# An early-fusion layer on one core: pipeline lists placed anew, decay folded into the rows, a shorter key root, and the key-value state in 32x32 blocks

## The chip, the core and the metric

One core of a Trainium2 chip runs the whole program. The metric is device time in microseconds (us), as the median of several runs. Five engines work side by side, each through its own list of instructions in order: TensorE (PE, with its weight loads shown as PEld), VectorE (DVE), ScalarE (ACT), GpSimd (POOL) and SyncE (SP, which starts most transfers). They wait for each other by semaphores.

## The reference

Sixteen images of 196 patches and 128 text rows each make 324 tokens per image, of 128 columns.

```
tok  = layernorm(concat[patches @ W_main, left, right, up, down shifted patches @ W_s])   # 196 rows
h    = concat[tok, txt]                                                                   # 324 rows
X    = layernorm(h);  q, k = xpos(X @ Wq), xpos(X @ Wk);  v = X @ Wv                       # 8 heads of 16
k    = group_norm(k) per head;  q = silu(q)
out  = (q k^T * 0.9^(n-m) for n >= m) v;   h = h + relu(out + X)
X2   = layernorm(h);  h = h + top1_of_8_experts(X2) + gelu(X2 @ sw1.T) @ sw2.T
```

## The kernel before

**Stages.** Images go through a software pipeline; then the shared feed-forward network runs over 41 tiles of 128 tokens, and then 48 tiles of tokens sorted by expert run in a loop. An image has three row tiles of 98, 98 and 128 tokens (`TILES`, `WIDTH`).

**What sets the order.** Each engine has a hand-written function `step(n, at)`, run for n = 0 to 15; `at(lag)` lets image n - lag take part. What is left of the last images, the routing and the first tiles of the shared network stand as plain calls behind it. No scheduler moves anything; an engine that waits holds all that is behind it in its list.

**Attention without a loop over keys.** Decay is split: rows are scaled by 0.9^-n (`gamma_neg`) on one side and 0.9^n (`gamma_pos`) on the other. Within a tile `scores` gives all 8 heads, `mask` (DVE, line 1512) multiplies by a causal mask. Earlier tiles enter by a state: `states` (PE, 1055) forms k^T v over 98 rows as 128x128, `mask_state` (DVE, 1633) keeps the head blocks, and `mix` (PE, 1097) reads it with `q_t`. `mix_input` (PE, 1091) adds X by a product with a diagonal matrix of `gamma_neg`. `scores` waits for `state_masked`, since both lie in the same banks; `scores` of tiles 1 and 2 wait for the mask ahead of them.

**The key root.** Group norm needs 1/sqrt of 24 variances per row. `newton` makes it on DVE in `NEWTON` = 11 small dependent instructions (lines 1469 to 1480), of 24 columns each: a first guess from the bits in two, then three rounds of three. `key_norm` on POOL waits for the last.

**Token chain of an image.** `grid_copy`, `near_copies` (ACT) move patch results, `tokens` (PE) puts them in token order, `tok_stats`, `tok_eps` (DVE), `tok_root` (POOL, 512), `tok_offset` (DVE, 1550), `tok_apply` (ACT), `tok_gain` (POOL, 520), then `key_gain` (POOL, 556) of another image and `tok_bias` (POOL).

**Layer norms.** `ln_eps` (DVE, 1588) writes variances, `ln_root` (POOL, 542) takes the power, `ln_offset` (DVE, 1598) makes the shift, `norm_in` (ACT) writes X, `turn_xin` and `qkv` (PE) go on, `rotate` (DVE) applies xpos in two instructions per tile, and `rotated` (POOL, 503) adds the halves.

Of the kernel before, what the change touches and what calls it, by code (L numbers as in the profile page):

```python
# [7 lines left out]
I32 = mybir.dt.int32  # L8
# [40 lines left out]
    ("identity", P), ("select_same", P), ("select_neighbours", 4 * HD), ("minus_half", 2),  # L49
    ("causal", P), ("block_diag", P), ("before", P), ("ones", P), ("cos", TILES * P), ("sin", TILES * P),  # L50
    ("gamma_neg", TILES), ("gamma_pos", TILES), ("gamma_neg_diag", TILES * P), ("head_of_two", 2),
# [61 lines left out]
def build(nc, x, txt, patch_w, params, w_qkv, w13, w2, sw1, sw2, consts, out):  # L113
    ctx = ExitStack()
    with ctx:
# [63 lines left out]
        state = sb("state", [P, 2, P])  # L179
# [83 lines left out]
        state_ps = quad[:, 1, 0:2 * P]  # L263
# [10 lines left out]
        def hidden_ps(c, q):  # L274
# [13 lines left out]
            ln1_stat ln1_meanvar xin_done norm_vars ln_rstd_s shift_s k_vars newton_k v_init xt_done xt_copied  # L288
# [41 lines left out]
        NEWTON = 11  # L330
# [144 lines left out]
        def _(pool):  # L475
# [58 lines left out]
            def ln_root(a):  # L534
# [5 lines left out]
                if a > LN2_AFTER:  # L540
# [3 lines left out]
                                        ALU.pow).then_inc(s["ln_rstd_s"], 1)  # L544
# [27 lines left out]
            def step(n, at):  # L572
                if at(1, ROUNDS):
                    ln_root(n - 1)
                if at(2):
                    rotated(n - 2, 2)
                    key_centre(n - 2)
# [7 lines left out]
                if at(2):  # L585
                    key_norm(n - 2)
                    key_bias(n - 2)
                if at(1):
                    rotated(n - 1, 0)
                    rotated(n - 1, 1)  # L590
# [18 lines left out]

            rotated(14, 2)  # L610
            ln_root(15)
            key_centre(14)
            rotated(15, 0)
            key_gain(14)
# [8 lines left out]
            scatter(1)  # L623
            key_norm(15)
            key_bias(15)
            ln_root(17)
            scatter(2)
            scatter(3)
            ln_root(18)
# [51 lines left out]
        def _(act):  # L681
            q3 = qt_ps.rearrange("p (t n) -> p t n", t=TILES)

            def v_copy(i, t):
# [4 lines left out]
                if i > 1:  # L689
# [6 lines left out]
                                     ACT.Identity,  # L696
                                     scale=const("gamma_neg")[:, t:t + 1]).then_inc(s["v_done"], 1)
# [90 lines left out]
            def near_copies(i):  # L788

                square_ps = patch_ps(i).rearrange("p (i j) -> p i j", i=GRID)  # L790
                for dst, rows_to, rows_from, cols_to, cols_from, src in (
                        (64, (0, GRID), (0, GRID), (1, GRID), (0, GRID - 1), 64),
                        (96, (0, GRID), (0, GRID), (0, GRID - 1), (1, GRID), 96),
                        (0, (1, GRID), (0, GRID - 1), (0, GRID), (0, GRID), 64),
# [17 lines left out]
            def step(n, at):  # L812
                if at(3):
                    v_copy(n - 3, 2)
# [16 lines left out]
                if at(3):  # L831
                    q_heads(n - 3, 1)
                    q_heads(n - 3, 0)
                    q_plain(n - 3)
                if at(0):
# [1207 lines left out]
```

## Time and profile before

| | us |
|---|---|
| median of 3 runs | 478.73 (477.93 to 480.87) |
| the profiled execution | 479.79 |
| its span, first to last instruction | 477.7 |
| PE busy | 434.8 |
| DVE busy | 279.4 |
| POOL busy | 288.3 |
| ACT busy | 234.7 |

The profile is of one execution. Busy time of PE holds the modelled end of each product, so that a PE shown as busy can be waiting. Shares over the span mix three stages: the images (to about 270 us), the shared network (to about 332 us) and the expert loop (to about 467 us).

### The profile page before, as it was taken

Reading aid. Unit: us, or ns where it says so; the run is one execution under the profiler, and the core shown is the slowest. Engines: PE = TensorE matmul, PEld = TensorE weight load, DVE = VectorE, ACT = ScalarE, POOL = GpSimd, SP = SyncE. Lnnn points to the kernel's source line nnn. Section 1 sums busy time; section 2 is a strip of 40 time slices with the busy share of each in tenths; the row PEclk is TensorE's granted clock in tenths of the full one; section 3 lists DMA queues with packets and bytes.
Section 4 is the critical chain, followed back from the end, with each engine's and each line's share of the span. In section 5 each row is a group of like instructions: output and inputs, shape, how many; then the busy total and the mean of one; then the engine's idle time right before and its main releaser. Section 6 shows DMA issues by size and latency. Waiting matters only on the chain.

```text
span 477.7 us, 12531 instructions
## 1 busy us (share of the span) xinstructions
PE 434.8 (91%) x3774; PEld 353.4 (74%) x3775; DVE 279.4 (58%) x953; ACT 234.7 (49%) x564; POOL 288.3 (60%) x327
## 2 busy tenths in 40 slices
PE   3579999999999989998799999999999999999991
PEld 3446667777776767765566677668999999999990
DVE  1257999999999999999964560011333333333330
ACT  2455576777776668775844633432333233323320
POOL 4356656575666657566452557750677777776771
PEclk9777999999999999999979999999999999999997
DMA  8941002323312232111101237623678888887830
GB/s 310 362 144 52 15 15 75 95 78 102 103 39 79 75 95 80 52 29 52 52 13 39 85 97 243 192 83 91 206 244 256 258 248 269 243 275 243 257 114 0
DMA packets 48498, 64.01 MB, mean 134 GB/s; under 512 B 6278, under 2 KB 37512, under 8 KB 48322
## 3 DMA queue, kind: packets, MB, share of 16 engines
q1 hardware_dynamic: 43778, 54.57, 37.7%
q0 software_dynamic: 4384, 8.06, 5.3%
q10 hardware_dynamic: 288, 0.77, 0.5%
q8 instruction: 26, 0.43, 0.4%
q14 instruction: 22, 0.18, 0.1%
HBM read 49.42 MB, written 12.27 MB: 129 GB/s over the span
## 4 chain that ended last, share of the span: by engine, by line
PE 60%; DVE 12%; ACT 9%; issue 5%; POOL 1%; POOLq 0%; ACTq 0%; DVEq 0%
PE bank L1398 9%; PE quad L1415 9%; PE bank L1228 8%; PE quad L1217 6%; PE quad L1405 4%; PE bank L1405 4%; PE quad L1074 4%; ACT near_sb L796 4%; DVE work L1512 3%; PE bank L1091 2%; PE bank L1030 2%; PE bank L1102 2%; DVE square L1475 2%; DVE rot_b L1499 2%; PE bank L1000 2%
## 5 line engine op out<-in xcount | busy, mean ns | idle before, releaser
L657 POOL DMA_INDIRECT out<-work,token_buf x48 | 49.0, 1021 | 22.0 <-issue 19.2
L648 POOL DMA_INDIRECT work<-base_rows,token_buf x48 | 49.1, 1023 | 17.2 <-issue 16.0
L987 PE MATMUL bank<-x_sb,patch_w_sb 128*128 128x196 f32 x180 | 49.3, 377 | 5.9 <-DMA patch_w_sb<-in_patch_w 5.9
L1512 DVE TENSOR_TENSOR work<-quad,const_sb 98x784 f32<-98x784 f32 (+1 forms) x48 | 50.3, 1048 | 6.6 <-PE quad L1074 4.7
L1415 PE MATMUL quad<-w_sb,x_sb 128*128 x384 | 50.8, 275 | 0.0
L1398 PE MATMUL bank<-row_t,w_sb 128*128 128x128 f32 x384 | 50.8, 275 | 0.0
L604 POOL DMA_INDIRECT sorted_rows<-packed,slot_of x41 | 40.1, 977 | 14.9 <-issue 11.9
L1415 PEld LDWEIGHTS quad<-w_sb,x_sb 128*128 128x128 f32 x384 | 46.7, 192 | 0.2 <-issue 0.2
L945 ACT ACTIVATE row_t<-bank 128x128 f32<-128x128 f32 x48 | 13.3, 278 | 68.0 <-PE bank L1385 68.0
L1398 PEld LDWEIGHTS bank<-row_t,w_sb 128*128 128x128 f32 x384 | 46.7, 192 | 0.0
L1030 PE MATMUL bank<-qkv_w_sb,xin_t 128*128 128x384 f32 x96 | 43.0, 531 | 3.7 <-ACT xin_t L774 2.8
L741 ACT ACTIVATE token_buf<-rows,shift,rstd 128x128 f32<-128x128 f32 x96 | 40.3, 485 | 10.2 <-DVE shift L1598 10.2
L987 PEld LDWEIGHTS bank<-x_sb,patch_w_sb 128*128 128x128 f32 x180 | 32.8, 212 | 14.4 <-DMA patch_w_sb<-in_patch_w 5.6
L952 ACT ACTIVATE x_sb<-bank 128x512 f32<-128x512 f32 x48 | 28.7, 597 | 26.3 <-PE bank L1398 26.3
L503 POOL TENSOR_TENSOR qk<-rot_a,rot_b 128x256 f32<-128x256 f32 x48 | 34.4, 729 | 8.3 <-DVE rot_b L1499 8.3
L542 POOL TENSOR_TENSOR rstd<-var_sb,const_sb 128x6 f32<-128x6 f32 x19 | 25.4, 1339 | 22.8 <-DVE var_sb L1588 22.5
L1913 DVE TENSOR_TENSOR x_sb<-x_sb,bank 128x512 f32<-128x512 f32 x24 | 16.5, 687 | 37.9 <-PE bank L1405 33.0
L1913 DVE TENSOR_TENSOR x_sb<-x_sb,quad 128x512 f32<-128x512 f32 x24 | 16.5, 688 | 37.6 <-PE quad L1405 37.6
L1217 PE MATMUL quad<-normed_t_all,sw_sb 128*128 128x512 f32 (+1 forms) x80 | 34.5, 562 | 0.1
L1814 DVE TENSOR_TENSOR rows<-bank,rows 128x512 f32<-128x512 f32 (+1 forms) x11 | 7.2, 651 | 43.5 <-PE bank L1228 43.0
L1074 PE MATMUL quad<-work,k_t 32*98 32x196 f32 (+1 forms) x384 | 30.7, 388 | 1.8 <-DVE state L1633 1.3
L705 ACT ACTIVATE mix_t<-bank 128x98 f32<-128x98 f32 (+1 forms) x48 | 12.5, 260 | 40.0 <-PE bank L1102 39.5
(153 smaller groups left out, 987.3 us busy)
## 6 DMA issues: line engine op xcount, KB each, us to landing
w_sb<-in_w SPq DMA_DIRECT2D x48, 512.0 KB
x_sb<-in_x SPq DMA_DIRECT2D x15, 588.0 KB, 4.4
token_buf<-sorted_rows SPq DMA_DIRECT2D x48, 66.0 KB
rows<-base_rows SPq DMA_DIRECT2D x10, 256.0 KB, 4.3
base_rows<-rows SPq DMA_DIRECT2D x10, 256.0 KB, 4.0
w_sb<-in_w SPq DMA_DIRECT2D x1, 2048.0 KB, 8.9
base_rows<-rows SPq DMA_DIRECT2D x16, 98.0 KB
base_rows<-rows SPq DMA_DIRECT2D x16, 64.0 KB
```

What stands on the lines that cost most here:

```text
L604: nc.gpsimd.indirect_dma_start(out=sorted_rows, out_offset=bass.IndirectOffsetOnAxis(ap=slot_of[0:w, k:k + 1].bitcast(U32), axis=0), in_=p ...
L648: nc.gpsimd.indirect_dma_start(out=base_c[:, off % 4, :], out_offset=None, in_=base_rows, in_offset=bass.IndirectOffsetOnAxis(ap=id_of(off ...
L657: nc.gpsimd.indirect_dma_start(out=out_rows, out_offset=bass.IndirectOffsetOnAxis(ap=id_of(off), axis=0), in_=fin_c[:, off % 4, :], in_off ...
L741: ins = nc.scalar.activation(dst[:, t, :], rows[:, i * TILES + t, :], ACT.Identity, bias=shift[:, k, t:t + 1], scale=rstd[:, k * TILES + t ...
L987: mm = nc.tensor.matmul(patch_ps(i), patch_w_sb[:, k, :], x_sb[:, i % 3, k, :], start=(k == 0), stop=(k == KC - 1))
L1030: nc.tensor.matmul(qkv_ps, xin_t[:, t, :], qkv_w_sb[:, :], start=True, stop=True).then_inc(s["qkv_done"], 1)
L1074: mm = nc.tensor.matmul(score_ps(t)[:, r, :, :], k_t[rows_of, t, 0:w], q_two[rows_of, t, :, 0:w], start=True, stop=True)
L1217: nc.tensor.matmul(hidden_ps(c, q)[:, 0:n], sw1_sb[:, q * P:(q + 1) * P], normed_t_all[:, c * GROUP * P:c * GROUP * P + n], start=True, st ...
L1228: mm = nc.tensor.matmul(shared_ps[c % 2][0:w, at:at + P], gelu_sb[c % 2][:, q, at:at + w], sw2_sb[:, q, :], start=(q == 0), stop=(q == IC ...
L1398: mm = nc.tensor.matmul(silu_ps[b][:, c * P:(c + 1) * P], w13_sb[:, w, c * P:(c + 1) * P], row_t[:, b, :], start=True, stop=True)
L1415: mm = nc.tensor.matmul(down_ps[b], gated[:, b, c * P:(c + 1) * P], w2_sb[:, bass.ds(e * INNER + c * P, P)], start=(c == 0), stop=(c == IC ...
L1512: nc.vector.tensor_tensor(probs[0:w, t % 2, :, 0:w].rearrange("p (r e) n -> p r e n", e=2), score_ps(t), const("causal")[0:w, 0:w].unsquee ...
```

## The change

- **Decay in the rows.** `ln_root` gets a second POOL instruction that multiplies the first three of the six roots by `gamma_neg`, so X leaves `norm_in` already scaled; the cos and sin tables take `gamma_pos` in return, `v_copy` no longer scales, and `mix_input` becomes a transpose against the identity.
- **Tokens.** The patch weights are ordered so that `tokens` needs no selection: its two 128-wide products become transposes.
- **Key root.** 8 instructions in place of 11.
- **State.** 128x64 in place of 128x256: `states` makes, for each of its three products, four of 32 output rows and 32 columns; `mix` reads with four 32x32 blocks in four row groups; `mask_state` works on 64 columns.
- **Lists.** Every `step` and every list behind it is written in another order.

```diff
@@ newton
-        NEWTON = 11
+        NEWTON = 8
-                        ins = nc.vector.tensor_scalar(bits, v.bitcast(I32), 1, None, ALU.logical_shift_right)
-                    elif k == 1:
-                        ins = nc.vector.tensor_scalar(bits, bits, -1.0, float(0x5f3759df), ALU.mult, ALU.add)
-                    elif k % 3 == 2:
+                        ins = nc.vector.tensor_scalar(y.bitcast(I32), v.bitcast(I32), -0.5, float(0x5f3759df),
+                                                      ALU.mult, ALU.add)
+                    elif k == 1 or k == 5:
                         ins = nc.vector.tensor_tensor(y2, y, y, ALU.mult)
...
+                    elif k == 2:
+                        ins = nc.vector.tensor_tensor(y2, y2, v, ALU.mult)
+                    elif k == 3:
+                        ins = nc.vector.scalar_tensor_tensor(out=y2, in0=y2, scalar=-10.0 / 3.0, in1=y2,
+                                                             op0=ALU.add, op1=ALU.mult)
...
@@ ln_root
-                                        ALU.pow).then_inc(s["ln_rstd_s"], 1)
+                                        ALU.pow).then_inc(s["ln_root_s"], 1)
+                pool.wait_ge(s["ln_root_s"], a + 1)
+                nc.gpsimd.tensor_tensor(rstd[:, 0:TILES], rstd[:, 0:TILES], const("gamma_neg"),
+                                        ALU.mult).then_inc(s["ln_rstd_s"], 1)
@@ v_copy
-                                     ACT.Identity,
-                                     scale=const("gamma_neg")[:, t:t + 1]).then_inc(s["v_done"], 1)
+                                     ACT.Copy).then_inc(s["v_done"], 1)
@@ tokens
-                    nc.tensor.matmul(tok_ps(i)[0:HALF, t, :], grid_sb[:, i % 2, at:at + HALF],
-                                     const("select_same"), start=True, stop=False)
+                    nc.tensor.matmul(tok_ps(i)[0:HALF, t, :], grid_sb[:, i % 2, at:at + HALF], ident,
+                                     start=True, stop=False, is_transpose=True)
@@ states
-                        mm = nc.tensor.matmul(state_ps[:, n * P:(n + 1) * P],
-                                              qk[0:HALF, i % 2, 1, t, :], v_of(i, t, HALF),
-                                              start=(t == 0), stop=(t == n))
+                        for r in range(4):
+                            rows_of = slice(32 * r, 32 * r + 32)
+                            mm = nc.tensor.matmul(state_ps[rows_of, n * 2 * HD:(n + 1) * 2 * HD],
+                                                  qk[0:HALF, i % 2, 1, t, rows_of], v_of(i, t, HALF)[:, r, :, :],
+                                                  start=(t == 0), stop=(t == n))
@@ mix_input
-                nc.tensor.matmul(mix_ps[:, 0:w], xin[0:w, i % 3, t, :], diag, start=True, stop=False)
+                nc.tensor.matmul(mix_ps[:, 0:w], xin[0:w, i % 3, t, :], ident[0:w, 0:w],
+                                 start=True, stop=False, is_transpose=True)
@@ mix
-                    nc.tensor.matmul(mix_ps[:, 0:w], state[:, t - 1, :], q_t[:, t, 0:w],
-                                     start=False, stop=False)
+                    for r in range(4):
+                        rows_of = slice(32 * r, 32 * r + 32)
+                        nc.tensor.matmul(mix_ps[rows_of, 0:w], state[rows_of, t - 1, :], q_t[rows_of, t, 0:w],
+                                         start=False, stop=False)
@@ mask_state
-                                        const("block_diag").unsqueeze(1).broadcast_to([P, 2, P]),
+                                        const("block_diag").unsqueeze(1).broadcast_to([P, 2, 2 * HD]),
@@ ACT step, end of the list
+                if at(2):
+                    v_copy(n - 2, 2)
+                if at(5):
+                    normed_copy(n - 5)
                 if at(0):
                     grid_copy(n)
...
@@ ACT, behind the steps
-            gelu(0, 0)
             mix_copy(13, 2)
...
             key_square(15)
+            gelu(0, 0)
+            gelu(0, 1)
```

DVE, once per image, the key root (lines 1469 to 1480 before, 1483 to 1501 after) with what stands between its steps: 1550 and 1570 are `tok_offset`, 1496/1499 and 1516/1519 `rotate`, 1522 and 1542 `residual`, 1512 and 1532 `mask`. Before, the first seven steps of eleven:

```order
L1469 TENSOR_SCALAR guess<-var_sb 128x24
L1550 SCALAR_TENSOR_TENSOR tok_shift<-meanvar,tok_rstd 98x2
L1471 TENSOR_SCALAR guess<-guess 128x24
L1473 TENSOR_TENSOR square<-guess 128x24
L1475 SCALAR_TENSOR_TENSOR square<-square,var_sb 128x24
L1480 SCALAR_TENSOR_TENSOR guess<-square,guess 128x24
L1473 TENSOR_TENSOR square<-guess 128x24
L1496 TENSOR_TENSOR rot_a<-bank,const_sb 128x256
L1499 TENSOR_TENSOR rot_b<-bank,const_sb 128x256
L1475 SCALAR_TENSOR_TENSOR square<-square,var_sb 128x24
L1522 SCALAR_TENSOR_TENSOR rows<-bank,const_sb,rows 98x128
L1512 TENSOR_TENSOR work<-quad,const_sb 128x1024
```

After, the first seven steps of eight (the eighth, line 1501, follows at once):

```order
L1483 TENSOR_SCALAR guess<-var_sb 128x24
L1570 SCALAR_TENSOR_TENSOR tok_shift<-meanvar,tok_rstd 98x2
L1486 TENSOR_TENSOR square<-guess 128x24
L1488 TENSOR_TENSOR square<-square,var_sb 128x24
L1490 SCALAR_TENSOR_TENSOR square<-square 128x24
L1542 SCALAR_TENSOR_TENSOR rows<-bank,const_sb,rows 98x128
L1493 SCALAR_TENSOR_TENSOR guess<-square,guess 128x24
L1516 TENSOR_TENSOR rot_a<-bank,const_sb 128x256
L1519 TENSOR_TENSOR rot_b<-bank,const_sb 128x256
L1486 TENSOR_TENSOR square<-guess 128x24
L1532 TENSOR_TENSOR work<-quad,const_sb 128x1024
L1496 SCALAR_TENSOR_TENSOR square<-square,var_sb 128x24
```

`residual` moved in among the steps, the rotation stands one step earlier in the list, and the mask of the third tile now comes ahead of the last two steps.

DVE, once per image, from the state to the layer-norm shift (1633 and 1653 `mask_state`, 1588 and 1608 `ln_eps`, 1598 and 1618 `ln_offset`, 1606 and 1626 `key_sum`). Before:

```order
L1588 TENSOR_SCALAR var_sb<-meanvar 128x6
L1633 TENSOR_TENSOR state<-quad,const_sb 128x256
L1496 TENSOR_TENSOR rot_a<-bank,const_sb 128x256
L1499 TENSOR_TENSOR rot_b<-bank,const_sb 128x256
L1512 TENSOR_TENSOR work<-quad,const_sb 98x8x98
L1598 SCALAR_TENSOR_TENSOR shift<-meanvar,rstd 128x6
L1606 TENSOR_REDUCE gn_sum<-qk 128x24
```

After:

```order
L1516 TENSOR_TENSOR rot_a<-bank,const_sb 128x256
L1519 TENSOR_TENSOR rot_b<-bank,const_sb 128x256
L1653 TENSOR_TENSOR state<-quad,const_sb 128x64
L1467 BN_AGGR meanvar<-stats 128x2 x3
L1608 TENSOR_SCALAR var_sb<-meanvar 128x6
L1532 TENSOR_TENSOR work<-quad,const_sb 98x8x98
L1626 TENSOR_REDUCE gn_sum<-qk 128x24
L1618 SCALAR_TENSOR_TENSOR shift<-meanvar,rstd 128x6
```

The third rotation moved ahead of `mask_state` and `ln_eps`, so less stands between `ln_eps` and `ln_offset`; the moments of the second norm (1467) now come behind `mask_state`.

POOL, once per image, around `ln_root` (542; 546 is its new second instruction, 550 and 553 `key_centre`). Before:

```order
L503 TENSOR_TENSOR qk<-rot_a,rot_b 128x2x128 x2
L542 TENSOR_TENSOR rstd<-var_sb,const_sb 128x6
L503 TENSOR_TENSOR qk<-rot_a,rot_b 128x2x128
L550 TENSOR_TENSOR k_cent<-qk,gn_mean 128x384
L512 TENSOR_TENSOR tok_rstd<-tok_var,const_sb 98x2
L520 TENSOR_TENSOR tok_scaled<-tok_norm,par_sb 98x256
```

After:

```order
L503 TENSOR_TENSOR qk<-rot_a,rot_b 128x2x128 x3
L542 TENSOR_TENSOR rstd<-var_sb,const_sb 128x6
L546 TENSOR_TENSOR rstd<-rstd,const_sb 128x3
L553 TENSOR_TENSOR k_cent<-qk,gn_mean 128x384
L512 TENSOR_TENSOR tok_rstd<-tok_var,const_sb 98x2
L520 TENSOR_TENSOR tok_scaled<-tok_norm,par_sb 98x256
```

All three `rotated` of an image now stand together ahead of `ln_root`, which takes two instructions.

## Rows read from the trace of the kernel before

**Rows 1.** Windows: PE, PEld, DVE, ACT, POOL busy (instructions), PEclk, DMA, GB/s.
```profile
120.00:140.00 20.00, 19.30 (x183) 14.57 (x184) 18.69 (x74) 14.37 (x39) 13.05 (x17) 1.00 0.24 67
...
234.00:238.00 4.00, 2.73 (x18) 2.06 (x18) 3.83 (x12) 3.26 (x7) 2.90 (x4) 1.00 0.45 125
242.00:246.00 4.00, 4.00 (x11) 2.02 (x8) 3.76 (x20) 1.50 (x2) 2.53 (x2) 0.50 0.00 0
```

**Rows 2.** Chain of waits, order of time: start, us, engine, tile, line.
```profile
65.80 1.13 DVE work L1512
...
218.23 1.13 DVE work L1512
```

**Rows 3.** Groups on DVE, 60 to 220 us: busy, mean ns | idle before.
```profile
L1475 DVE SCALAR_TENSOR_TENSOR square<-square,var_sb 128x24 f32<-128x24 f32 x36 | 12.5, 347 | 0.8
...
L1522 DVE SCALAR_TENSOR_TENSOR rows<-bank,const_sb,rows 98x128 f32<-98x128 f32 x23 | 7.9, 342 | 0.0
...
L1633 DVE TENSOR_TENSOR state<-quad,const_sb 128x256 f32<-128x256 f32 x11 | 4.7, 424 | 0.0
```

**Rows 4.** Timeline, DVE and POOL, one key root: start, us, engine, line.
```profile
131.82 0.16 DVE L1550 SCALAR_TENSOR_TENSOR tok_shift<-meanvar,tok_rstd 98x2 f32<-98x2 f32 x1
131.91 0.18 DVE L1471 TENSOR_SCALAR guess<-guess 128x24 int32<-128x24 int32 x1
...
132.13 0.18 DVE L1473 TENSOR_TENSOR square<-guess 128x24 f32<-128x24 f32 x1
...
132.78 0.18 DVE L1473 TENSOR_TENSOR square<-guess 128x24 f32<-128x24 f32 x1
...
132.90 0.64 POOL L520 TENSOR_TENSOR tok_scaled<-tok_norm,par_sb 98x256 f32<-98x256 f32 x1 [1.12 <-ACT tok_norm L808]
...
133.50 0.86 POOL L556 TENSOR_TENSOR k_cent<-k_cent,par_sb 128x384 f32<-128x384 f32 x1
...
133.67 0.73 DVE L1475 SCALAR_TENSOR_TENSOR square<-square,var_sb 128x24 f32<-128x24 f32 x1
```

**Rows 5.** Timeline, DVE and POOL, a later image.
```profile
174.36 0.64 POOL L520 TENSOR_TENSOR tok_scaled<-tok_norm,par_sb 98x256 f32<-98x256 f32 x1 [1.12 <-ACT tok_norm L808]
...
174.51 1.35 DVE L1473 TENSOR_TENSOR square<-guess 128x24 f32<-128x24 f32 x1
...
174.96 0.86 POOL L556 TENSOR_TENSOR k_cent<-k_cent,par_sb 128x384 f32<-128x384 f32 x1
```

**Rows 6.** Timeline, DVE and POOL, from masked state to layer-norm shift.
```profile
126.33 0.42 DVE L1633 TENSOR_TENSOR state<-quad,const_sb 128x256 f32<-128x256 f32 x1
...
126.47 1.34 POOL L542 TENSOR_TENSOR rstd<-var_sb,const_sb 128x6 f32<-128x6 f32 x1 [0.40 <-DVE var_sb L1588]
...
127.55 0.98 DVE L1512 TENSOR_TENSOR work<-quad,const_sb 98x784 f32<-98x784 f32 x1
...
128.44 0.15 DVE L1598 SCALAR_TENSOR_TENSOR shift<-meanvar,rstd 128x6 f32<-128x6 f32 x1
```

**Rows 7.** Groups on POOL, 60 to 220 us.
```profile
L556 POOL TENSOR_TENSOR k_cent<-k_cent,par_sb 128x384 f32<-128x384 f32 x12 | 10.3, 862 | 0.0
...
L520 POOL TENSOR_TENSOR tok_scaled<-tok_norm,par_sb 98x256 f32<-98x256 f32 x12 | 7.7, 640 | 13.4 <-ACT tok_norm L808 13.4
```

**Rows 8.** Timeline, PE and PEld: an input add, a turn, states, small weight loads.
```profile
131.68 0.46 PE L1091 MATMUL bank<-const_sb,token_buf 98*128 98x98 f32 x2
...
131.98 0.27 PE L1117 MATMUL bank<-const_sb,mix_t 128*98 128x128 f32 x1
...
125.14 0.83 PE L1055 MATMUL quad<-v_pad,qk 98*128 98x128 f32 x6
...
174.51 0.33 PEld L1102 LDWEIGHTS bank<-work,v_pad 98*32 98x32 f32 x16
```

**Rows 9.** Groups on ACT, whole span: one table load.
```profile
L865 ACT ACT_TABLE_LOAD x3 | 3.8, 1283 | 0.1
```

**Rows 10.** Timeline, POOL, end of the shared part: [idle before <- releaser].
```profile
331.71 0.53 POOL L665 MEMSET work<- 128x512 f32 x1 [13.36 <-PE bank L1228]
```

More of the change, by code:

```diff
@@ L812, in step @@
             def step(n, at):
+                if at(1):
+                    near_copies(n - 1)
+                if at(2):
+                    norm_in(n - 2)
                 if at(3):
-                    v_copy(n - 3, 2)
+                    key_square(n - 3)
                 if at(4):
@@ L1147, in step @@
             def step(n, at):
+                if at(1):
+                    tokens(n - 1)
+                if at(4):
+                    mix(n - 4, 0)
+                if at(2):
+                    turn_xin(n - 2)
                 if at(4):
@@ L1331, in _ @@
             mix(15, 2)
+            hidden(1, 0)
+            turn_back(15, 2)
+            shared(0, 3)
             hidden(1, 1)
-            turn_back(15, 2)
             hidden(1, 2)
+            turn_normed(14)
             hidden(1, 3)
-            turn_normed(14)
             hidden(2, 0)
-            hidden(2, 1)
-            shared(1, 0)
             gates(14)
             turn_normed(15)
-            hidden(2, 2)
+            hidden(2, 1)
             gates(15)
+            shared(1, 0)
             shared(1, 1)
@@ L1347, in _ @@
             count(1)
+            hidden(2, 2)
             rank(1)
@@ L1701, in step @@
                     newton(n - 2, 0, 1)
+                if at(0):
+                    tok_offset(n)
+                if at(2):
+                    newton(n - 2, 1, 4)
+                if at(3):
+                    residual(n - 3, 0)
+                if at(2):
+                    newton(n - 2, 4, 5)
+                if at(1):
+                    rotate(n - 1, 0)
+                if at(2):
+                    newton(n - 2, 5, 6)
+                if at(3):
+                    mask(n - 3, 2)
+                if at(2):
+                    newton(n - 2, 6, 8)
+                if at(1):
+                    rotate(n - 1, 1)
+                if at(3):
+                    residual(n - 3, 1)
+                if at(0):
+                    ln1_stats(n)
+                if at(3):
+                    residual(n - 3, 2)
+                if at(0):
+                    ln1_moments(n)
+                if at(3):
+                    ln2_stats(n - 3)
+                if at(1):
+                    rotate(n - 1, 2)
+                if at(2):
+                    mask_state(n - 2)
+                if at(3):
+                    ln2_moments(n - 3)
+                if at(0, ROUNDS):
+                    ln_eps(n)
             nc.vector.memset(warm[:, :], 0.0).then_inc(s["warm_made"], 1)
@@ L1815, in add_base @@
                                         ALU.add).then_inc(s["base_done"], 1)
-            tok_offset(15)
-            newton(13, 1, 6)
-            rotate(14, 0)
-            newton(13, 6, 7)
-            residual(12, 0)
-            mask(12, 2)
-            newton(13, 7, 11)
-            rotate(14, 1)
-            residual(12, 1)
-            ln1_stats(15)
-            residual(12, 2)
-            ln1_moments(15)
-            ln2_stats(12)
-            rotate(14, 2)
-            ln2_moments(12)
-            mask_state(13)
-            ln_eps(15)
             key_sum(14)
             mask(13, 0)
+            take_logits(11)
+            key_mean(14)
             ln_offset(15)
-            key_mean(14)
-            take_logits(11)
+            choose(0, 0, SOME)
             mask(13, 1)
@@ L1881, in _ @@
             ln_eps(17)
+            mask(15, 0)
             mask(15, 1)
+            ln_offset(17)
+            residual(15, 0)
             mask(15, 2)
-            residual(15, 0)
-            ln_offset(17)
             residual(15, 1)
```

304 lines of the change are left out of this document (127 added, 177 removed).

## Prediction

> **What bounds the kernel now.** First the chain of waits. It shows the third tile's mask on DVE once per image, eleven images apart at 65.80 and 218.23 us [rows 2]: 152.43 / 11 = 13.86 us per image. Behind the images the chain is PE alone, product after product, through the shared network and the expert loop; POOL, which scatters the sorted rows meanwhile, had been idle 13.36 us when the shared part ended [rows 10]. So whatever makes the image part shorter shifts all behind it, and nothing behind it changes.
>
> Next, which engine sets 13.86 us. Between 120 and 140 us DVE is busy 18.69 of 20 us over 74 instructions, and PE shows 19.30 [rows 1]. PE's figure holds modelled ends: an input add shows 0.46 us for two passes, yet the next product starts 0.30 us after it [rows 8]. DVE's is real: its groups have almost no idle time ahead of them (0.8 us over 36 steps of the root, none ahead of residual and mask_state) [rows 3]. DVE is the bound in this stretch, PE and ACT follow it.
>
> A part of DVE's time is not work. A root step takes 0.18 us [rows 4], but the group of line 1475 has a mean of 0.347 [rows 3], because the step after the rotation takes 0.73: it starts at 133.67, while POOL runs key_gain from 133.50 for 0.86, and ends with it at 134.40 [rows 4]. In a later image a step that started 0.15 us into tok_gain was held 1.35 us, not to tok_gain's end at 175.00 but to key_gain's at 175.82 [rows 5]. Such steps read two operands in SBUF. Rotations, masks and residuals read one in PSUM; the residual group shows no such mean [rows 3].
>
> **The change part by part, per image.** The base is DVE's round of 13.86 us.
>
> *Root.* A step that needs the one just ahead of it starts 0.22 after that one (131.91 to 132.13), one whose input is long done about 0.1 after (131.82 to 131.91) [rows 4]. Before: 11 steps, 7 of them directly behind the step they need: 7 x 0.22 + 4 x 0.1 = 1.94. After: 8 steps, 3 so: 3 x 0.22 + 5 x 0.1 = 1.16. Gain 0.78.
>
> *mask_state.* 0.42 for 256 columns, and 0.98 for a mask of 784 [rows 6]: 0.56 / 528 = 1.06 ns a column, so 192 columns less give 0.20.
>
> *Order.* key_sum and key_mean, and the first norm's statistics and moments, stood in direct pairs and now have other work between: 2 x 0.12 = 0.24 (0 to 0.3).
>
> *The hold that goes.* (0.347 - 0.18) x 3 steps = 0.50 per image. This step now stands behind the mask, when key_gain and tok_bias are over.
>
> *A hold that comes.* Count from the start of tok_offset. tok_gain starts 1.08 later (131.82 to 132.90) [rows 4]; its chain through ACT is not changed. key_gain starts 0.60 behind it (174.36 to 174.96) [rows 5] and ends at 1.08 + 0.60 + 0.86 = 2.54. In the new list steps 1 to 3 follow tok_offset to 0.64, the residual takes to about 0.9 (mean 0.34 less the overlap of neighbours, [rows 3]), the next step starts there, 0.1 to 0.2 ahead of tok_gain and free, two rotations follow (0.89 from step to step less 0.22 = 0.67, from 132.78 to 133.67 [rows 4]), and the sixth step starts at about 1.66, still inside tok_gain, which ends at 1.72. By the image of [rows 5] it is held to 2.57 with everything behind it. A free step would have been done by 1.82: 0.75 lost. Its ends are 0 (let in between the two POOL instructions) and 1.4 (the step ahead of the rotations is caught as well).
>
> The Trainium skill (SBUF — State Buffer, Who interferes with whom) says that a VectorE instruction with two SBUF inputs contends with a GpSimd instruction that reads SBUF, and that whoever issues first has the shared port pair "for the whole instruction" while the other blocks. The first half agrees with the 0.73 us row. By the second, a step that meets tok_gain is let in at tok_gain's end and this loss is 0; the 1.35 us row ran on through the next instruction. The sum goes by the row; what the rule would make of the time is the first rival.
>
> *ln_root.* From ln_eps to ln_offset two rotations, mask_state and a mask stood between (126.39 to 128.44, POOL done at 126.47 + 1.34 = 127.81: 0.63 spare) [rows 6]. Now a mask and key_sum stand there: 0.9 + 0.5 = 1.4 us. POOL needs 0.08 + 1.34 and the new multiplication. For its price, 256 columns take 0.640 and 384 take 0.862 [rows 7], which leaves 0.20 for an instruction with next to no columns, and 0.1 between the two. That is 1.7 against 1.4 on DVE: a wait of 0.26 (0 to 0.5). Queued behind ln_offset on DVE: take_logits, key_mean and two masks.
>
> *Waits that stay.* mask of tile 0 comes 0.80 after mask_state's end, through scores on PE (126.75 to 127.55) [rows 6]; the new list has 0.7 of moments and variances there, so 0.1 is waited, as about 0.2 was. On ACT v_copy of the third tile now stands ahead of grid_copy and near_copies, and tokens on PE behind those: 0.1 for tok_stats. Together no change.
>
> Sum: -0.78 - 0.20 - 0.24 - 0.50 + 0.75 + 0.26 = -0.71, so 13.15 us per image.
>
> *PE.* An input add in two passes takes 0.30, in one 0.15; three per image and two products of tokens give 5 x 0.15 = 0.75 back [rows 8]. Six passes of states took 0.83 and become 24 small ones: sixteen small weight loads take 0.33 [rows 8], so 0.5, between 0.2 and 0.83. The state reads lie ahead of a wait for the mask. All this is hidden: PE is waiting for DVE at those places, and what is late next is DVE's list itself. Were PE the bound, the round would fall by about 1.1 and not 0.71. v_copy without a scale is worth nothing while ACT waits for the rotations.
>
> *Images in a round.* From the first mask of a third tile, one round ahead of 65.80, to 218.23: 12 x 0.71 = 8.5 us.
>
> *The last three images.* Two more such rounds, 1.4. Between gelu and silu ACT loads a table of 1.28 us three times for gelu [rows 9] and twice for silu; the new list needs two and one, so 2 x 1.28 less, and ACT idles at one of the two: 1.3. Sum 2.7; from -3 (the calls behind the steps are all placed anew, and a badly placed one costs a wait of one image's mask, 1 to 3 us) to +7 (2.6 + 1.4 and most of the 4 us that the clock cost there). Start of the program: as before, its transfers and first image are not touched but for a smaller table of constants.
>
> Together 8.5 + 2.7 = 11.2 us on the profiled execution: 479.79 - 11.2 = 468.6. That execution lies 1.06 above the median, so the median comes to **467.5 us**.
>
> **The rivals.**
> 1. *The port is let go at tok_gain's end.* The loss of 0.75 is 0, the round 12.4 us: 478.73 - 12 x 1.46 - 2.7 = 458.5. For it: key_gain and tok_bias also follow directly, and in [rows 4] the step came in between them. Against it: the 1.35 us row at just this pair. It is also the rule of the SBUF page.
> 2. *Both steps are caught.* If tok_offset comes 0.2 us earlier against the residual (turn_back of tile 0 now stands behind qkv on PE), the step ahead of the rotations falls into tok_gain and waits to 2.57; all behind it moves by another 0.7. Round 13.85, so only the last images gain: 478.73 - 2.7 = 476.
> 3. *ACT becomes what is waited for.* v_copy of the third tile holds grid_copy and near_copies until the third rotation; if that makes tokens 0.5 late, the round is 13.65: 478.73 - 2.5 - 2.7 = 473.5.
> 4. *Slower: PE falls to its lower clock among the images.* After four microseconds with PE busy 2.73 of 4 (234 to 238), the granted clock went to 0.50 (1.2 instead of 2.4 GHz) for 242 to 246, and PE showed 4.00 of 4 for it [rows 1]: eight microseconds of half speed cost about 4 us. A PE with 1.1 us less work per image has longer gaps. Once in every second image would be 6 x 4 = 24: 467.5 + 24 = 491. It decides from four such falls on, 16 us, which outweigh the 11.2. Against it: with 19.30 of 20 shown busy and 1.1 of each 13.2 us gone PE stays far above 2.73 of 4.
>
> **How the numbers follow.** Forecast 0.45 (its own range 462 to 472), rival 1 0.17, rival 2 0.18, rival 3 0.12, rival 4 0.08. The range 457 to 479 takes in rivals 1 to 3 and the bounds of the last images, and leaves out rival 4 and the far end of rival 1. A difference of 1%, 4.8 us, is about what a measurement of this kernel can tell from none. Faster than 473.9: forecast, rival 1, half of rival 3 and a few of rival 2, 0.72. Slower than 483.5: rival 4, 0.08. Within: 0.20.
>
> **What the changed profile would show.** Third-tile masks 13.1 to 13.2 us apart; the fifth and sixth root steps, one of them near 1 us long beside tok_gain and key_gain; line 1653 near 0.23 us; line 1618 waiting some 0.2 us for line 546; the new POOL instruction near 0.2; PE's clock at 1.00 between 60 and 220. The forecast is wrong if DVE shows long idle times ahead of masks or tok_stats, if the masks stay 13.8 apart with a held step, or if the distance from the last mask of a third tile to the expert loop grows by more than 3 us.

## The result

The changed kernel takes 474.05 us (median of 4 runs, 471.68 to 475.40) against 478.33 of the kernel before (476.77 to 480.87): a ratio of 0.989, 95% interval 0.986 to 0.992. Faster by 1.1%, where 467.5 (2.3%) was forecast. The profiled execution took 474.09, span 472.2 where that of before had 477.7: 5.5 us less (the medians differ by 4.3, since the profiled execution of before lay 1.5 above its median).

Where these 5.5 us are is read from the marks that [rows 2] used, the third tile's masks. Timeline of DVE, changed kernel (start, duration, engine, line):

```profile
65.56 1.21 DVE L1532 TENSOR_TENSOR work<-quad,const_sb 128x1024 f32<-128x1024 f32 x1
...
143.88 1.21 DVE L1532 TENSOR_TENSOR work<-quad,const_sb 128x1024 f32<-128x1024 f32 x1
...
158.21 1.21 DVE L1532 TENSOR_TENSOR work<-quad,const_sb 128x1024 f32<-128x1024 f32 x1
...
172.77 1.21 DVE L1532 TENSOR_TENSOR work<-quad,const_sb 128x1024 f32<-128x1024 f32 x1
...
212.19 1.21 DVE L1532 TENSOR_TENSOR work<-quad,const_sb 128x1024 f32<-128x1024 f32 x1
```

Eight of the twelve rounds last 13.00 to 13.15 us, as the one ahead of 143.88; the first lasts 13.66 (a held root step, shown below) and a late one 13.38 (13.15 was forecast). Two in the middle last 14.33 and 14.56, 2.8 us too long together. Windows of 2 us there, and one two rounds earlier (PE, PEld, DVE, ACT, POOL busy, then PEclk, DMA share, GB/s):

```profile
124.00:126.00 2.00, 1.29 (x16) 0.87 (x15) 1.96 (x6) 1.78 (x6) 1.48 (x3) 1.00 0.86 216
...
148.00:150.00 2.00, 2.00 (x42) 1.34 (x40) 1.66 (x9) 1.89 (x6) 1.64 (x3) 1.00 0.48 91
150.00:152.00 2.00, 1.29 (x16) 0.87 (x16) 1.97 (x6) 1.78 (x5) 1.48 (x3) 1.00 0.81 275
152.00:154.00 2.00, 2.00 (x29) 1.32 (x27) 1.86 (x7) 1.54 (x5) 0.97 (x2) 0.65 0.64 195
154.00:156.00 2.00, 2.00 (x11) 1.04 (x12) 0.95 (x6) 1.30 (x3) 0.88 (x2) 0.50 0.05 11
156.00:158.00 2.00, 2.00 (x27) 0.91 (x25) 0.93 (x4) 0.00 (x0) 1.49 (x3) 0.50 0.00 0
158.00:160.00 2.00, 2.00 (x17) 1.61 (x9) 1.69 (x5) 1.56 (x5) 0.19 (x1) 0.65 0.00 0
```

PE is busy 1.29 of 2 us, then its granted clock drops to 0.50 (1.2 of 2.4 GHz) until 159. Two rounds earlier PE is busy the same 1.29 and its clock stays at 1.00, so that figure alone does not bring the fall. Before, the profile has no such fall among the images: its clock fell behind 238 [rows 1]. It is not this one execution alone: the mean granted clock of the changed kernel's four executions is 0.946 to 0.956, and of all executions of the kernel before that the experiments were compared with 0.968 to 0.983.

Behind the mask at 212.19 nothing was gained: from there to the end 260.0 us, before 259.5 (477.7 less 218.15). The window rows and the PE timeline say why (before it the idle time, behind the arrow who ended it):

```profile
224.00:228.00 4.00, 4.00 (x40) 1.87 (x43) 3.04 (x11) 0.66 (x3) 1.50 (x2) 0.57 0.11 27
...
232.00:236.00 4.00, 2.13 (x19) 1.79 (x20) 3.63 (x13) 2.26 (x4) 1.96 (x3) 0.81 0.02 5
236.00:240.00 4.00, 4.00 (x28) 1.73 (x28) 2.51 (x10) 1.29 (x3) 1.88 (x3) 0.50 0.01 2
```

```profile
221.91 0.33 PE L1025 MATMUL bank<-const_sb,token_buf 128*128 128x128 f32 x1 [1.17 <-ACT token_buf L747]
...
235.55 1.22 PE L1229 MATMUL bank<-normed_t_all,sw_sb 128*128 128x512 f32 x1 [1.87 <-DVE slot_of L1805]
```

The clock falls twice instead of once, each time behind a wait of PE that the new lists brought: for the layer norm of image 15, and of hidden(0,1) (line 1229) for the slots of the first batch. Not each such wait is followed by a fall: the kernel before waits 1.01 at 215.69 for X of image 14, and its clock stays at 1.00.

So: 0.1 ahead of the first mask, 12 rounds 5.8 (8.6 without the fall), -0.5 behind.

Inside one round, the changed kernel's DVE and POOL (answers to [rows 4 to 6]):

```profile
109.63 0.21 DVE L1653 TENSOR_TENSOR state<-quad,const_sb 128x64 f32<-128x64 f32 x1
...
110.16 0.39 DVE L1608 TENSOR_SCALAR var_sb<-meanvar 128x6 f32<-128x6 f32 x1
...
111.69 0.54 DVE L1626 TENSOR_REDUCE gn_sum<-qk 128x24 f32<-128x384 f32 x1
112.27 0.17 DVE L1618 SCALAR_TENSOR_TENSOR shift<-meanvar,rstd 128x6 f32<-128x6 f32 x1
...
116.36 0.18 DVE L1493 SCALAR_TENSOR_TENSOR guess<-square,guess 128x24 f32<-128x24 f32 x1
...
117.12 0.78 DVE L1486 TENSOR_TENSOR square<-guess 128x24 f32<-128x24 f32 x1
```

```profile
109.80 0.73 POOL L503 TENSOR_TENSOR qk<-rot_a,rot_b 128x256 f32<-128x256 f32 x1 [0.25 <-DVE rot_b L1519]
...
112.05 0.19 POOL L546 TENSOR_TENSOR rstd<-rstd,const_sb 128x3 f32<-128x3 f32 x1
...
116.37 0.67 POOL L520 TENSOR_TENSOR tok_scaled<-tok_norm,par_sb 98x256 f32<-98x256 f32 x1 [1.11 <-ACT tok_norm L814]
117.00 0.86 POOL L559 TENSOR_TENSOR k_cent<-k_cent,par_sb 128x384 f32<-128x384 f32 x1
```

The sixth root step is held as forecast, by key_gain, for 0.60 (0.78 less 0.18). The fifth starts 0.01 us ahead of tok_gain and goes free. The new multiplication ends at 112.24, and ln_offset starts 0.58 behind key_sum (111.69 to 112.27); in e13 an instruction that does not need the root stands there and starts 0.46 behind it. So about 0.12 is waited, and not 0.26.

In the first of the twelve rounds the residual waits 0.17 for PE, the fifth step starts 0.08 us into tok_gain and is held 1.42:

```profile
63.47 1.42 DVE L1493 SCALAR_TENSOR_TENSOR guess<-square,guess 128x24 f32<-128x24 f32 x1
```

```profile
63.39 0.64 POOL L520 TENSOR_TENSOR tok_scaled<-tok_norm,par_sb 98x256 f32<-98x256 f32 x1 [1.11 <-ACT tok_norm L814]
63.98 0.86 POOL L559 TENSOR_TENSOR k_cent<-k_cent,par_sb 128x384 f32<-128x384 f32 x1
64.80 0.63 POOL L529 TENSOR_TENSOR rows<-tok_scaled,par_sb 98x256 f32<-98x256 f32 x1
```

It ends at 64.89, with key_gain (64.84), and is not held through tok_bias (line 529, to 65.43), though that follows key_gain as directly as key_gain follows tok_gain.

### The profile page after: what moved, and what is told of

Read it like the earlier page. It is cut to its first block and busy times, and to the rows that moved or that the text cites. A ratio compares the mean times of both kernels' runs of the same rounds, so it can differ in the third digit from the quotient of the medians.

```text
span 472.2 us, 13300 instructions
## 1 busy us (share of the span) xinstructions
PE 427.0 (90%) x4174; PEld 331.8 (70%) x4175; DVE 267.7 (57%) x905; ACT 229.9 (49%) x562; POOL 292.1 (62%) x346
## 5 line engine op out<-in xcount | busy, mean ns | idle before, releaser
L607 POOL DMA_INDIRECT sorted_rows<-packed,slot_of x41 | 40.0, 976 | 16.0 <-issue 12.4
L952 ACT ACTIVATE row_t<-bank 128x128 f32<-128x128 f32 x48 | 13.3, 278 | 68.0 <-PE bank L1400 68.0
L503 POOL TENSOR_TENSOR qk<-rot_a,rot_b 128x256 f32<-128x256 f32 x48 | 34.3, 727 | 13.4 <-DVE rot_b L1519 13.4
```

Source lines behind the costliest of these rows:

```text
L503: nc.gpsimd.tensor_tensor(qk[:, i % 2, :, t, :], rot_a[:, rot_buf(i, t), :, :], rot_b[:, rot_buf(i, t), :, :], ALU.add).then_inc(s["qk_don ...
L607: nc.gpsimd.indirect_dma_start(out=sorted_rows, out_offset=bass.IndirectOffsetOnAxis(ap=slot_of[0:w, k:k + 1].bitcast(U32), axis=0), in_=p ...
```

## The experiments

The theory that the result suggests (A): the round is DVE's sum as forecast, and what is missing went to PE, by falls of its clock and by new waits behind the images. Its rivals: PE's own work bounds the round, or the falls have nothing to do with the change. Ratios are to the kernel before on the same chip, five rounds, with 95% intervals; e2 has none, since its executions lie 9 us apart. "Round" is the usual distance of third-tile masks in the profile (changed kernel: 13.04).

| run | median us | ratio | round |
|---|---|---|---|
| e1 two-pass products | 486.58 | 1.014 (1.011 to 1.018) | 14.28 |
| e2 gates twice | 480.68 | none | 13.05 to 13.2 |
| e3 mask first | 470.79 | 0.983 (0.980 to 0.986) | 12.96 |
| e4 old lists | 479.82 | 1.002 (1.000 to 1.004) | 13.59 |
| e5 root ahead | 468.51 | 0.977 (0.975 to 0.980) | 12.96 |
| e6 e5 + two-pass | 476.43 | 0.995 (0.992 to 0.998) | 13.63 |
| e7 tail | 472.63 | 0.985 (0.981 to 0.989) | 13.04 |
| e8 root of eleven | 481.31 | 1.004 (1.002 to 1.006) | 13.70 |
| e9 e5 + e7 | 468.05 | 0.974 (0.971 to 0.978) | 12.96 |
| e10 before + root of eight | 475.63 | 0.992 (0.989 to 0.995) | 13.4 to 13.7 |
| e11 state wide | 471.96 | 0.987 (0.983 to 0.991) | 13.09 |
| e12 patch late | 516.15 | 1.076 (1.073 to 1.079) | 16.8 to 17.3 |
| e13 logits early | 476.00 | 0.994 (0.992 to 0.996) | 13.0 to 13.3, two of 13.7 |
| e14 e5 + logits late | 471.64 | 0.985 (0.982 to 0.989) | 13.0 |

**e1, two-pass products.** In `tokens` and `mix_input`:

```diff
-                                     start=True, stop=False, is_transpose=True)
+                                     start=True, stop=False)
```

> The changed kernel with the input add and the two token products as ordinary products again (two passes on PE instead of one), about 0.75 us more PE work per image, lists unchanged. Theory A (the changed lists leave PE too idle, its clock falls once among the images and more often behind them): no stretch below 1.00 between 60 and 215 us, all masks of a third tile 13.0 to 13.1 us apart, about 2.8 us less than the changed kernel, 471.3. Theory B (PE is the next bound right behind DVE): every round grows by 0.2 to 0.75, 476 to 483. Theory C (the fall of the clock at 152 us has nothing to do with PE's work): it stays as often as before, time within 0.7 of the changed kernel.

Clock 1.00 from 50 to 235 us, as theory A had it, yet the rounds are 14.28, which no theory had. The DVE and POOL rows of one round:

```profile
122.25 0.35 DVE L1542 SCALAR_TENSOR_TENSOR rows<-bank,const_sb,rows 98x128 f32<-98x128 f32 x1 [0.18 <-PE bank L1128]
122.51 1.40 DVE L1493 SCALAR_TENSOR_TENSOR guess<-square,guess 128x24 f32<-128x24 f32 x1
123.84 0.41 DVE L1516 TENSOR_TENSOR rot_a<-bank,const_sb 128x256 f32<-128x256 f32 x1
```

```profile
122.42 0.64 POOL L520 TENSOR_TENSOR tok_scaled<-tok_norm,par_sb 98x256 f32<-98x256 f32 x1 [1.11 <-ACT tok_norm L814]
123.02 0.86 POOL L559 TENSOR_TENSOR k_cent<-k_cent,par_sb 128x384 f32<-128x384 f32 x1
```

The residual waits 0.18 us for PE, so the fifth step starts 0.09 us into tok_gain instead of just ahead of it, and is held 1.40 us, through tok_gain and key_gain. That is rival 2 of the prediction, in every round, set off by a small delay: 1.22 of the 1.24 us.

**e2, gates twice.** In `gates`:

```diff
-                for k in range(first, packed_until(i)):
+                for k in 2 * list(range(first, packed_until(i))):
```

> The changed kernel with the gate products of each image issued twice (0.4 to 0.8 us more on PE, just where PE waits 0.3 to 0.56 us for the mask of tile 0). Theory A: the gap is filled, the clock stays at 1.00 between 60 and 215 us, 471 to 472. Theory B: the second set runs past the end of the mask and makes the scores late, rounds longer by 0.1 to 0.4, 475 to 479. Theory C: fall as often as before, 474.

Inconclusive: the executions lie between 473.2 and 482.4. The profile still has a fall among the images (at 128 us), so filling the wait for the mask alone does not prevent it. It comes 0.7 us behind a wait of PE of 0.30 for the logits (127.30).

**e3, mask first.** DVE's list:

```diff
-                if at(2):
-                    newton(n - 2, 5, 6)
                 if at(3):
                     mask(n - 3, 2)
                 if at(2):
-                    newton(n - 2, 6, 8)
+                    newton(n - 2, 5, 8)
```

> The changed kernel with the sixth root step (held 0.78 us beside key_gain) moved behind the mask of the third tile, with the last two steps. Theory A (DVE's list is the sum that bounds the round): the step takes 0.18, the round falls from 13.04 to about 12.5, 12 rounds give 6.5, and PE is less idle per round so that the clock falls less: 465 to 468. Rival (PE is next): the round stops near 12.8, where PE's 0.5 us of waiting is used up: 470 to 472. Rival (a wait takes its place: key_norm on POOL is late): round 13.0, 474.

The hold is gone, but the round gains 0.08 and not 0.55. DVE now waits instead: 0.29 for turn_back of the third tile and 0.32 for the scores of the first. 12.96 is the next limit, between the two rivals. The profile has one fall among the images, at 74, one round behind a fifth step held for 1.41 (62.88).

**e4, old lists.** The changed functions in the lists of before, `newton` called for 0 to 1, 1 to 5, 5 to 6 and 6 to 8.

> The changed operations (eight root steps, state blocks, decay in the rows, one-pass transposes) in the lists of the kernel before; of the root steps three fewer stand ahead of and behind the rotation. Theory A (the lists matter little in a round, the shorter root and the narrow masked state carry it): round 13.0 to 13.2, time 471 to 475 as the clock lets it, near the changed kernel. Rival (the lists carry it): the step behind the rotation is held by key_gain for 0.7 or more and mask_state meets a late root, round 13.4 to 13.7, 475 to 478.

The rival held in the round, 13.59; the time is 1.8 above its range, with a fall of the clock from 210 to 221. The sixth step takes 0.86 beside key_gain there too, and PE waits up to 0.8 for the neighbour copies and 0.7 for the logits. With the old lists the new operations are worth 0.2 us a round and nothing in the time, with the new ones 0.75 (before, rounds of 13.70 and 13.88 take turns; the 13.86 of the prediction is a mean with the one round of 14.64 in which [rows 5] was held).

**e5, root ahead.** e3 and, in the same list:

```diff
-                    newton(n - 2, 1, 4)
+                    newton(n - 2, 1, 5)
                 if at(3):
                     residual(n - 3, 0)
-                if at(2):
-                    newton(n - 2, 4, 5)
```

> The changed kernel with no root step left inside tok_gain and key_gain: the fifth step comes ahead of the residual, the last three behind the third tile's mask. Theory A (PE's list, with its wait for the mask of tile 0, is the next bound): rounds of 12.9 to 13.0 as with the mask moved alone, though DVE has 0.6 us less held time than in the changed kernel; 469 to 472. Rival (DVE's sum bounds the round): 12.4 to 12.5, 464 to 466.

Theory A in the round: 12.96 again, and no step is held. The time is 0.5 below its range; the profile has no fall between 60 and 215 us.

**e6, e5 with two-pass products.**

> The kernel with no root step inside tok_gain and key_gain, with the input add and the token products as ordinary products again (two passes, 0.75 us more PE work per image). Two-pass products alone had made the round 14.28, with the fifth root step held 1.40 us. Theory A (that was the hold, set off by a late residual, and PE bounds the rest): rounds 13.4 to 13.7, 477 to 480, no step held. Rival (PE's own work gave the 1.24 us): rounds 14.2, 486. Rival (DVE bounds the round and PE's 0.75 is hidden): rounds 13.0, 471.

Theory A in the round, 13.63, and no 1.40 us row; the time is just below its range. Above 12.96 the round follows PE: 0.75 us more on PE, by the prediction's price, is 0.67 more in the round.

**e7, tail.** Behind the images' lists, on DVE and on PE:

```diff
-            slots(0)
             take_logits(12)
             mask(14, 0)
+            slots(0)
...
-            hidden(0, 1)
             mix_input(14, 0)
             scores(14, 1)
             mix(14, 0)
+            hidden(0, 1)
```

> The changed kernel with two calls moved behind the images' lists: DVE forms the slots of the first batch behind the first mask of image 14 instead of ahead of it, and PE's hidden(0,1), which waits for those slots, stands behind mix(14,0) instead of ahead of scores(14,1). Theory A (that new wait, 1.87 us of idle PE, and the fall of the clock behind it ate the gain of the last images): the wait is gone or under 0.7, one fall of the clock less behind 230 us, 470.5 to 472.5. Rival (PE's work behind the images sets the end and the wait only moves): within 0.7 of 474.

The 1.87 us wait became two of 0.86 and 0.79, so most of it moved. From the mask of image 12 to the end it is 257.3 instead of 260.0, with one fall fewer behind 220. But the fall that is missing is the one at 224, ahead of the moved calls, though PE waits 1.17 for image 15 here too (223.13). So the 2.7 us are not shown to come from the two calls. The median gains half of that, inside the interval, and the fall among the images is still there (at 168). Runs of this one kernel sort by clock: mean 0.954 took 475.0 and 475.3, 0.962 to 0.968 took 469.0 to 472.7.

**e8, root of eleven.** The old `newton` in the new list:

```diff
-                    newton(n - 2, 6, 8)
+                    newton(n - 2, 6, 11)
```

> The changed kernel with the old root of eleven steps: the three more steps stand with the last two behind the third tile's mask, each directly behind the one that it needs. Theory A (DVE's sum bounds the round, root term 0.78): 3 x 0.22 = 0.66 more, rounds 13.7, 482. Rival (DVE and PE wait for each other and half of a shorter root is hidden): rounds 13.3 to 13.4, 477 to 479. Rival (PE alone bounds the round): 13.05, 474.

Theory A to the hundredth: 13.70. The profile has two falls among the images, at 74 and 104.

**e9, e5 and e7 together.**

> The kernel with no root step inside tok_gain and key_gain, together with the two calls moved behind the images' lists. If both gains hold together: 468.5 less about 1.5, 467. Rival (the end of the images is set by PE's work and the clock, whatever the order of two calls): 468.5.

468.05, between the two forecasts and 0.3% below e5 by the ratios, whose intervals overlap. It is the fastest version run. From the mask of image 12 to the end its profile takes 259.05, that of e5 259.24, and both have two falls there: without a difference in the clock the two calls are worth 0.2.

**e10, the kernel before with the root of eight alone.**

> The kernel before with nothing but the root of eight steps (one fewer ahead of the rotation, two fewer behind the mask). By the prediction's price (0.66 to 0.78 less on DVE): rounds 13.1 to 13.2, 470 to 472. Theory A (in the old lists DVE then waits elsewhere, for PE, ACT and the step held by key_gain): rounds 13.5 to 13.7, 476 to 479.

Theory A in the round, the time just below its range: the step behind the rotation is again held (0.76), and three steps fewer give about 0.2 of the 0.66 us.

**e11, state wide.** The state as 128x256, six full products, one product per state read.

> The changed kernel with the state as 128x256 again (six products of full width, one product per state read, masked state 256 columns wide). Theory A (mask_state stands on the path, 0.20): rounds 13.25, 476 to 477. Rival (hidden in the wait for the scores behind it): 13.05, 474. Rival (PE's fewer small products make up for it): 12.9 to 13.0, 473.

The masked state takes 0.42 again and `states` on PE 0.83, but the round grows by 0.05 only, and the time can't be told from the changed kernel's (0.987 against 0.989). ln_eps behind it shows why:

```profile
122.59 0.42 DVE L1649 TENSOR_TENSOR state<-quad,const_sb 128x256 f32<-128x256 f32 x1
...
123.33 0.17 DVE L1604 TENSOR_SCALAR var_sb<-meanvar 128x6 f32<-128x6 f32 x1
```

0.17 here, 0.39 in the changed kernel, where it starts inside the third `rotated` and ends with it (110.53). So far as these rows tell, the 0.2 us saved is waited there.

**e12, patch late.** e5, and on PE:

```diff
-                if at(0):
-                    patches(n, 5)
                 if at(3):
                     scores(n - 3, 0)
                 if at(5):
                     gates(n - 5)
+                if at(0):
+                    patches(n, 5)
```

> The kernel with no root step inside tok_gain and key_gain, with the last patch product of an image moved behind the gate products, into the 0.3 to 0.56 us that PE waits there for the mask of tile 0. Theory A (12.96 is PE's floor: its work and this wait): rounds 12.6 to 12.75, 464.5 to 466.5. Rival (the grid copy and the neighbour copies on ACT then come late for the token products): rounds 13.0 to 13.3, 469 to 473.

The rival, over ten times its price. The token products wait 1.09 us for the neighbour copies, and the clock falls in every round:

```profile
132.22 0.32 PE L1007 MATMUL bank<-const_sb,grid_sb 128*98 128x128 f32 x1 [1.09 <-ACT near_sb L802]
```

```profile
129.00:131.00 2.00, 1.72 (x17) 1.12 (x16) 1.80 (x6) 0.91 (x3) 1.47 (x3) 1.00 0.91 270
131.00:133.00 2.00, 0.91 (x12) 0.72 (x15) 0.77 (x2) 1.95 (x6) 0.78 (x1) 0.98 0.69 205
133.00:135.00 2.00, 2.00 (x23) 1.39 (x23) 1.79 (x10) 1.52 (x5) 0.70 (x1) 0.50 0.00 0
135.00:137.00 2.00, 2.00 (x11) 0.82 (x6) 0.67 (x4) 0.83 (x3) 1.09 (x2) 0.50 0.04 8
137.00:139.00 2.00, 2.00 (x27) 0.88 (x25) 1.33 (x4) 0.01 (x1) 0.96 (x2) 0.50 0.00 0
```

**e13, logits early.** The changed kernel, and on DVE:

```diff
+                if at(5):
+                    take_logits(n - 5)
                 if at(1, ROUNDS):
                     ln_offset(n - 1)
-                if at(5):
-                    take_logits(n - 5)
```

> The changed kernel with one DVE instruction moved by one place: take_logits ahead of ln_offset, so that it no longer waits behind the layer-norm root on POOL and PE's 0.17 us wait for it behind the 0.33 to 0.56 us wait for the mask goes. Theory A (the changed kernel's rounds stand at the edge at which PE's clock falls, and this second wait tips some): rounds 13.0 as before, no fall between 60 and 215 us in most executions, 471 to 472. Rival (the falls come by chance or from elsewhere): time and mean clock as the changed kernel's, 473 to 475.

Neither. Rounds without a fall are 13.0 to 13.3, and two are 13.7, because the fifth step there starts 0.05 and 0.08 us behind tok_gain's start and is held through both POOL instructions:

```profile
117.73 1.45 DVE L1493 SCALAR_TENSOR_TENSOR guess<-square,guess 128x24 f32<-128x24 f32 x1
```

```profile
117.68 0.64 POOL L520 TENSOR_TENSOR tok_scaled<-tok_norm,par_sb 98x256 f32<-98x256 f32 x1 [1.11 <-ACT tok_norm L814]
118.27 0.86 POOL L559 TENSOR_TENSOR k_cent<-k_cent,par_sb 128x384 f32<-128x384 f32 x1
```

In the other rounds without a fall the step starts up to 0.02 behind tok_gain's start and goes free (0.17 to 0.18). Four falls of the clock stand among its images, at 61, 129, 157 and 184, though the wait for the logits is gone; the last three begin 1.5 to 2.1 us behind a wait of 0.55 to 0.56 for the mask. So that second wait is not needed for a fall.

**e14, logits late.** e5, and on DVE:

```diff
-                if at(5):
-                    take_logits(n - 5)
                 if at(2):
                     key_mean(n - 2)
+                if at(5):
+                    take_logits(n - 5)
```

> The kernel with no root step inside tok_gain and key_gain (468.5), with take_logits behind key_mean, one place later: PE gets a second wait of 0.05 to 0.15 us behind its wait for the mask, DVE's work is the same. Theory A (the second wait tips the clock): falls of 2.9 us among the images in many executions, 470 to 474, rounds without a fall 12.95 to 13.05. Rival (such a wait matters only by its own length): 468.5 to 469.5, no fall.

Theory A. The same two products on PE, the scores and the input add that needs the logits out of its bank, e5 first, then e14:

```profile
110.53 0.59 PE L1083 MATMUL quad<-work,k_t 32*98 32x196 f32 x8 [0.33 <-DVE work L1532]
111.22 0.30 PE L1099 MATMUL bank<-const_sb,token_buf 98*128 98x98 f32 x1
```

```profile
111.44 0.59 PE L1083 MATMUL quad<-work,k_t 32*98 32x196 f32 x8 [0.33 <-DVE work L1532]
112.20 0.30 PE L1099 MATMUL bank<-const_sb,token_buf 98*128 98x98 f32 x1 [0.18 <-DVE logits L1662]
```

The second starts 0.69 behind the first in e5 and 0.76 in e14; in e13, where it need not wait, 0.55. So e5 waits there too, only shorter than e14 by less than 0.1 us (its row prints no wait). With that little more, one fall appears in the profile (the clock near 0.50 from 113 to 119 us, two rounds 3.0 us too long) and the median rises by 3.1; the intervals of the ratios lie apart. Five of six executions have a mean clock of 0.956 to 0.958, those of e5 0.965 and more. The changed kernel has the longer wait (0.17) as well.

## Why the prediction failed

**The round** was right: 13.15 forecast, 13.04 measured (a mean of 13.12 over the twelve), 8.6 us in all without the fall (8.5). That the sum came so near is in part luck: the four terms measured by themselves are off by 0.12 to 0.15 each, two either way, and cancel. The terms:
- *Root*, 0.78: e8 gives 0.66, three steps of 0.22.
- *A hold that comes*, 0.75: 0.60, at key_gain alone, since the sixth step came 0.08 behind tok_gain's end.
- *mask_state*, 0.20: 0.05 (e11, with PE's part in it); a step is shorter and the next one is held beside `rotated`.
- *ln_root*, 0.26: 0.12 on DVE, but it moved the logits, and PE waits 0.17 for them.
- *Order and the hold that goes*, 0.74: not taken apart, but the lists together are worth 0.55 (e4). That neither half gives its price alone (e4, e10) the prediction did not see: in the old lists the freed time is waited for PE, ACT and POOL.

**DVE as the only bound** held just as far as it had to. "Were PE the bound, the round would fall by about 1.1": PE's chain, with its wait for DVE's mask of the first tile in it, stops the round at 12.96 (e3, e5), 0.08 below, and above it a round follows PE (e6). By e3 and e5, which free DVE of the held step, rival 1's round of 12.4 could not have come with these lists.

**The clock** is the first step that failed. The sum put it at nothing: rival 4 was argued away because PE was shown busy 19.3 of 20 us, a mean in which single waits do not show. And it was priced as several falls or none: one fall, 2.8 us, takes a third of the gain of the rounds. e14 and e12 show that longer waits of PE bring falls: less than 0.1 us more, one in the profile, and a wait of 1.09, one per round.

**The last three images** are the second, -2.7 forecast and +0.5 measured. The windows from the mask of image 12 to that of image 15, the last, show where (start:end, us, busy times, then PEclk, DMA share, GB/s); before, the changed kernel, e9 and e7:

```profile
218.15:260.18 42.03, 37.98 (x370) 25.80 (x360) 31.47 (x110) 22.57 (x49) 20.36 (x23) 0.92 0.15 41
```

```profile
212.19:253.98 41.79, 37.37 (x432) 21.63 (x431) 30.49 (x104) 21.84 (x52) 21.21 (x27) 0.88 0.15 41
```

```profile
207.55:248.34 40.79, 36.46 (x432) 21.41 (x432) 30.33 (x105) 22.07 (x54) 21.55 (x27) 0.92 0.15 42
```

```profile
213.40:252.45 39.05, 34.83 (x432) 20.63 (x431) 29.70 (x104) 21.76 (x52) 21.35 (x27) 0.96 0.16 44
```

With the new lists this stretch goes by the granted clock: 41.8 to 42.0 us at 0.88 (the changed kernel, e3, e11), 40.7 to 40.9 at 0.92 (e5, e9, e13, e14), 39.05 at 0.96 (e7); runs with more work there (e1, e2, e6, e8) take longer. At the clock of before, 0.92, it gains about 1.2, near the two rounds' 1.4; the lower clock takes 1.0 of that: the clock failed here as among the images. The table load's 1.3 is not to be seen: both loads that went stood in this stretch (four before, two after, and one behind it in both), and beyond the rounds it gained nothing at that clock. PE works nearly without a break behind the last mask, and there it is 217.5 us with the old operations (before, e10) and 218.0 to 218.5 with the new ones (e4 218.0, the changed kernel 218.2; e2, which doubles the gates, apart): 0.7 more, for which no run shows the cause.

Of the 5.7 us between forecast and profile, 2.8 are the fall and 3.2 the end (about 1.0 clock, 0.7 behind the last mask, the rest the table loads and rounds); the rounds and the start give 0.3 back.

**Rival 2** came in one round of twelve, the first (63.47), and stood within 0.02 us in most others (116.36 against 116.37); e1 fell into it in every round and e13 in two. Held steps of 1.40 to 1.45 us bear out [rows 5]: the hold runs through both POOL instructions. By the Trainium skill (SBUF — State Buffer, Who interferes with whom) the blocked engine waits for the whole instruction that was first; here it waits for key_gain too, which follows tok_gain directly, but not for tok_bias, which follows key_gain directly. What makes the difference no run shows.

**Open:** why one round and not another with the same waits (150 to 152 against 124 to 126). e13 and e3 show falls without the printed wait for the logits. The chance of a fall rises with PE's waits, but what decides in a single round was not found. One rival stands untested: the change also made five products of each image transposes. The profiles with ordinary products (before, e10, e1, e6) have no fall between 60 and 215 us, though in e1 PE waits 0.4 for the mask and 0.4 for v_copy in each round. e14 and e5 have the same transposes, so the wait counts in any case; whether the transposes count too, no run separates. The end with both changes (e9) was not clearly better than without.

## What to carry to other kernels

Before a list is placed, print the starts of instructions that compete for a port on both engines; a margin of 0.01 us is none (one round of twelve was caught). Move the step that could be caught to where nothing competes (e5: two moves, 1.2% beyond the change). And once one engine's list is short enough that another is next, look at that engine's single waits and not at its mean busy time: on PE less than 0.1 us more of waiting went with a fall of the clock of 3 us. Before a gain is put down to moved calls, compare stretches of the same granted clock (e7 against e9).

## What was not expected of the hardware

Less than 0.1 us more of waiting on PE, at a place where it already waits 0.33 to 0.56, was followed by 6 us at clock 0.50. And a DVE step that started 0.05 us behind a POOL instruction lasted 1.45 us, one that started 0.02 us behind it or 0.01 ahead 0.18.
